# Routing per batch beside the next batch's attention, and other waits at the stage borders, in a one-core decoder layer

### Which function is being tuned?

```python
h = rmsnorm(x, ln1_w)
q, k, v = h @ wq, h @ wk, h @ wv          # 16 query heads, 4 key/value heads of 128
q, k = rope(rmsnorm(q, qnorm_w)), rope(rmsnorm(k, knorm_w))
attn = softmax(causal(q @ k.T / sqrt(128)))
x1 = x + (attn @ v) @ wo
t = rmsnorm(x1, ln2_w)
sig = sigmoid(t @ router_w)
topi = top_k(sig + router_bias, 2)
aff = sig[topi] / sum(sig[topi])
moe = sum over the 2 experts e of  aff * ((silu(t @ wg[e]) * (t @ wu[e])) @ wd[e])
return x1 + moe
```

### Which lines change?

Each batch but the last is routed while the next one is in attention: ScalarE takes the squares and scales the rows between the heads, TensorE makes transposes, logits and ranks between the heads of the output projection, VectorE does the picks there. The norm's weight is applied to the transposed rows. Counts are carried from batch to batch, so that the rows of an expert can be sent before the totals are known: the DRAM buffer for them now has 2048 rows for each of the 8 experts (33.5 MB in place of 10.2 MB), and its zeros are written in the cross attention stage, no longer at the start of self attention. The tile loads find their place by a register. The last batch is routed in the expert stage, where the x1 load stands behind the first two row loads. The wait for the last store of queries and keys moves to the load that reads it, and the wait for the last x1 store to the expert stage. The first key head and the first two query heads come in loads of their own. The hardware loops over batches are unrolled.

```diff
 def slot(t, i, s, left):                      # cross attention, SyncE
+    sp.dma_start(xs_dram[bass.ds(t * XS_STEP, XS_STEP), :].rearrange("(j p) d -> p j d", p=P),
+                 blank[:, :].unsqueeze(1).to_broadcast([P, XS_STEP // P, DIM])).then_inc(blank_out, 16)
     sp.wait_ge(y_ready, t + 2)
...
 # projection, SyncE
-            store_qk(B - 1, CH - 1)
+            store_qk(B - 1, CH - 1, qk_last)
...
 # self attention, SyncE
-                sp.wait_ge(x1_out, (b + 1) * CH * 16)
                 if more:
+                    sp.wait_ge(R.x1_out, (b + 1) * CH * 16)
+                    sp.wait_ge(h2_ready, (b + 1) * CH)
                     load_residual(b + 1)
...
-            load_keys(0)
+            load_keys(0, 0, 1, k_first)
+            load_queries(0, 0, 0, 2, q_first)
             sp.dma_start(ident[:, :], const_dram[:, C_ID:C_ID + P]).then_inc(cst_in, 16)
             sp.dma_start(neg[:, :], const_dram[:, C_NEG:C_NEG + P]).then_inc(cst_in, 16)
+            load_keys(0, 1, KV)
+            load_queries(0, 0, 2, QG)
+            load_values(0)
...
-            sp.wait_ge(blank_set, 1)
-            for j in range(MT):
-                sp.dma_start(xs_dram[j * P:(j + 1) * P, :], blank[:, :]).then_inc(blank_out, 16)
...
 # self attention, TensorE, behind the output projection of head h
+                    if b >= 1:
+                        if h == 1:
+                            turn_rows(b - 1, 0)
+                            turn_rows(b - 1, 1)
+                        elif h == 3:
+                            route(b - 1, 0)
+                            route(b - 1, 1)
+                            turn_rows(b - 1, 2)
+                            turn_rows(b - 1, 3)
+                        elif h == 5:
+                            route(b - 1, 2)
+                            route(b - 1, 3)
+                        elif h == 11:
+                            ranks(b - 1)
...
 # self attention, ScalarE, behind the exponentials of head h
+                    if b >= 1 and 1 <= h < 1 + CH:
+                        square(b - 1, h - 1)
+                    if b >= 1 and 7 <= h < 7 + CH:
+                        scale_rows(b - 1, h - 7)
...
 # self attention, VectorE, behind the split of output head h
+                        elif h == 9:
+                            pick_expert(nc, then, R, r, 0)
+                        elif h == 10:
+                            drop_expert(nc, then, R, r)
+                        elif h == 11:
+                            pick_expert(nc, then, R, r, 1)
+                            nc.vector.tensor_tensor(R.two[:], R.pick[:, 0, R.tiles(r), :], R.pick[:, 1, R.tiles(r), :], ALU.add).then_inc(chosen, 1)
+                        elif h == 13:
+                            dve.wait_ge(ranked, r + 1)
+                            places(nc, then, R, r, counts(1), counts(2))
...
 # expert stage, SyncE
-            for b in range(B):
-                sp.dma_start(x1[:, b * CH:(b + 1) * CH, :], x1_dram[b * SEQ:(b + 1) * SEQ, :].rearrange("(t p) d -> p t d", p=P)).then_inc(x1_in[b], 16)
...
             def load(j):
-                sp.dma_start(xr[:, j % 2, :], xs_dram[j * P:(j + 1) * P, :]).then_inc(xr_got[j % 2], 16)
+                at = sp.value_load(row_i[0:1, j:j + 1], min_val=0, max_val=XS_ROWS - P)
+                sp.dma_start(xr[:, j % 2, :], xs_dram[bass.ds(at, P), :]).then_inc(xr_got[j % 2], 16)
...
+            sp.wait_ge(R.sent, 16 * 2 * TILES)
+            sp.wait_ge(owned, 1)
             load(0)
             load(1)
+            sp.wait_ge(R.x1_out, 16 * TILES)
+            for b in range(B):
+                sp.dma_start(x1[:, b * CH:(b + 1) * CH, :], x1_dram[b * SEQ:(b + 1) * SEQ, :].rearrange("(t p) d -> p t d", p=P)).then_inc(x1_in, 16)
...
 # expert stage, GpSimd
             for j in range(2):
-                for t in range(TILES):
-                    nc.gpsimd.indirect_dma_start(xs_dram, bass.IndirectOffsetOnAxis(slot_i[:, j, t:t + 1], 0), h2[:, t, :], None).then_inc(sent, 16)
+                for i in range(CH):
+                    n = last * CH + i
+                    nc.gpsimd.indirect_dma_start(xs_dram, bass.IndirectOffsetOnAxis(R.row_i[:, j, n:n + 1], 0), R.h2[:, i, :], None).then_inc(R.sent, 16)
```

More of the change, by code:

```diff
@@ L2179, with __init__, sb, tiles @@
 QG = 4
-def self_attention(nc, F, const_dram, xn_dram, qk_dram, v_dram, x1_dram, xs_dram):
+class Route:
+    def __init__(self, nc, ctx):
+        def sb(n, s, d=F32):
+            return ctx.enter_context(nc.sbuf_tensor(f"ro_{n}", s, d))
+        I32 = mybir.dt.int32
+        self.ident, self.upper, self.ones = sb("ident", [P, P]), sb("upper", [P, P]), sb("ones", [P, P])
+        self.x1 = sb("x1", [P, CH, DIM])
+        self.h2 = sb("h2", [P, CH, DIM])
+        sem = semaphores(nc, ctx, "ro")
+        self.x1_out, self.sent = sem("x1_out"), sem("sent")
+        self.hT = sb("hT", [P, 2, KT, P])
+        self.ln2, self.rw, self.rb = sb("ln2", [P, KT]), sb("rw", [P, KT, EXPERTS]), sb("rb", [P, EXPERTS])
+        self.rank, self.first_row = sb("rank", [P, EXPERTS]), sb("first_row", [P, EXPERTS])
+        self.ms, self.rs, self.eps, self.half = sb("ms", [P, CH]), sb("rs", [P, CH]), sb("eps", [P, CH]), sb("half", [P, CH])
+        self.shape = [P, CH, EXPERTS]
+        self.ex, self.key, self.eq, self.two, self.off = (sb(n, self.shape) for n in ("ex", "key", "eq", "two", "off"))
+        self.top = sb("top", [P, CH])
+        self.row = sb("row", [P, 2, CH])
+        self.row_i = sb("row_i", [P, 2, TILES], I32)
+        self.sig, self.place = sb("sig", [P, TILES, EXPERTS]), sb("place", [P, TILES, EXPERTS])
+        self.pick = sb("pick", [P, 2, TILES, EXPERTS])
+        self.count = sb("count", [P, EXPERTS])
+    def tiles(self, r):
+        return slice(r * CH, (r + 1) * CH)
+    def per_expert(self, v):
+        return v.unsqueeze(1).to_broadcast(self.shape)
@@ new lines, in score_keys, with pick_expert @@
+def score_keys(nc, then, R, r):
+    then(nc.vector.tensor_scalar(R.ex[:], R.ex[:], 1.0, None, ALU.add))
+    then(nc.vector.reciprocal(R.sig[:, R.tiles(r), :], R.ex[:]))
+    then(nc.vector.tensor_tensor(R.key[:], R.sig[:, R.tiles(r), :], R.per_expert(R.rb[:, :]), ALU.add))
+def pick_expert(nc, then, R, r, turn):
+    then(nc.vector.tensor_reduce(R.top[:, :], R.key[:], AX.X, ALU.max))
+    then(nc.vector.tensor_tensor(R.eq[:], R.key[:], bc(R.top[:, :], EXPERTS), ALU.is_equal))
+    then(nc.vector.tensor_tensor(R.eq[:], R.eq[:], R.per_expert(R.rank[:, :]), ALU.mult))
+    then(nc.vector.tensor_reduce(R.top[:, :], R.eq[:], AX.X, ALU.max))
+    then(nc.vector.tensor_tensor(R.pick[:, turn, R.tiles(r), :], R.eq[:], bc(R.top[:, :], EXPERTS), ALU.is_equal))
@@ new lines, in drop_expert, with places @@
+def drop_expert(nc, then, R, r):
+    then(nc.vector.tensor_scalar(R.eq[:], R.pick[:, 0, R.tiles(r), :], -1e30, None, ALU.mult))
+    then(nc.vector.tensor_tensor(R.key[:], R.key[:], R.eq[:], ALU.add))
+def places(nc, then, R, r, totals, within):
+    then(nc.vector.tensor_copy(R.off[:, 0, :], R.count[:, :]))
+    for i in range(CH):
+        to = R.off[:, i + 1, :] if i + 1 < CH else R.count[:, :]
+        then(nc.vector.tensor_tensor(to, R.off[:, i, :], totals[:, i, :], ALU.add))
+    then(nc.vector.tensor_tensor(R.place[:, R.tiles(r), :], R.off[:], within, ALU.add))
@@ L2185, in self_attention, with expert_rows @@
+def expert_rows(nc, then, R, r):
+    then(nc.vector.tensor_tensor(R.key[:], R.place[:, R.tiles(r), :], R.per_expert(R.first_row[:, :]), ALU.add))
+    for turn in range(2):
+        then(nc.vector.tensor_tensor(R.eq[:], R.pick[:, turn, R.tiles(r), :], R.key[:], ALU.mult))
+        then(nc.vector.tensor_reduce(R.row[:, turn, :], R.eq[:], AX.X, ALU.add))
+def self_attention(nc, F, R, const_dram, xn_dram, qk_dram, v_dram, x1_dram, xs_dram, qk_last):
     with ExitStack() as ctx:
@@ L2227, in self_attention @@
         y_sum, x1_ready = sem("ysum"), sem("x1")
-        blank_set, blank_out = sem("blank"), sem("blank_out")
+        route_in, set_up, sq_done, eps_added, rs_ready, h2_ready, h_turned, hT_ready, logits, ex_done = (
+            sem(x) for x in ("route_in", "set_up", "sq", "eps_added", "rs", "h2", "h_turned", "hT", "logits", "ex"))
+        step, chosen, ranked, routed = (sem(x) for x in ("step", "chosen", "ranked", "routed"))
+        k_first, q_first = sem("k_first"), sem("q_first")
         block = ctx.enter_context(nc.Block())
@@ L2329, in _, with turn_rows, route, ranks @@
             pe.wait_ge(cst_ready, 1)
-            with pe.Fori(0, B) as b:
+            def turn_rows(r, i):
+                pe.wait_ge(h2_ready, r * CH + i + 1)
+                for k in range(KT):
+                    tr = pe.transpose(Bk[i % 2][:, k * P:(k + 1) * P], R.h2[:, i, k * P:(k + 1) * P], ident[:, :])
+                tr.then_inc(h_turned, 1)
+            def route(r, i):
+                pe.wait_ge(hT_ready, r * CH + i + 1)
+                for k in range(KT):
```

(152 more changed lines are left out.)

233 lines of the change are left out of this document (99 added, 134 removed).

### What does the profiler show before the change?

The page is one execution under the profiler, slowest core; times in us unless marked ns, Lnnn a source line. Parts: engine busy times, 40 slices in busy tenths (PEclk is TensorE's granted clock), DMA queues, the critical chain, the costliest instruction groups (busy, mean ns, idle before and its releaser), DMA issues. The chain is left out here.

```text
span 3610.8 us, 61689 instructions
## 1 busy us (share of the span) xinstructions
PE 3259.4 (90%) x19364; PEld 2612.2 (72%) x19364; DVE 2152.5 (60%) x4607; ACT 1910.1 (53%) x4662; POOL 1600.4 (44%) x3063
## 2 busy tenths in 40 slices
PE   5799999999999999999898898899799999973992
PEld 3688888888888888888786555688567777762441
DVE  5577777767676777777543888555275575621223
ACT  3576767677777767676321777444364454530110
POOL 2677777777777787777310000455330000004103
PEclk8899999999999999999999999999899999976996
DMA  4222222222222222222533000333452112063325
GB/s 114 53 70 65 57 65 72 62 73 65 68 64 69 57 65 69 65 70 71 171 93 117 9 17 18 94 117 101 152 186 82 56 37 93 0 203 134 120 92 162
DMA packets 428055, 302.27 MB, mean 84 GB/s; under 512 B 130896, under 2 KB 348368, under 8 KB 426736
## 3 DMA queue, kind: packets, MB, share of 16 engines
q1 hardware_dynamic: 422768, 283.74, 26.8%
q0 software_dynamic: 5120, 16.78, 1.4%
HBM read 190.75 MB, written 109.71 MB: 83 GB/s over the span
## 5 line engine op out<-in xcount | busy, mean ns | idle before, releaser
L634 PE MATMUL gd_PJ<-xn_lead,gd_w_rest 128*128 128x512 f32 x1024 | 421.3, 411 | 0.0
L634 PE MATMUL gd_PJ<-xn_lead,gd_w_lead 128*128 128x512 f32 x1024 | 403.3, 394 | 0.0
L634 PE MATMUL gd_PJ<-xn_rest,gd_w_lead 128*128 128x512 f32 x1024 | 402.0, 393 | 0.0
L1076 POOL TENSOR_TENSOR gd_T<-gd_T,gd_prod 32x14 f32<-32x14 f32 (+6 forms) x896 | 320.3, 358 | 70.2
L1073 POOL TENSOR_TENSOR gd_prod<-gd_L,gd_T 32x14 f32<-32x14 f32 (+6 forms) x896 | 296.3, 331 | 70.2
L799 DVE SCALAR_TENSOR_TENSOR gd_conv<-gd_pre,gd_cur_a,gd_conv 128x512 f32<-128x512 f32 x384 | 293.7, 765 | 9.8 <-ACT gd_conv L957 3.0
L634 PEld LDWEIGHTS gd_PJ<-xn_lead,gd_w_lead 128*128 128x128 f32 x1024 | 193.7, 189 | 43.5
L634 PEld LDWEIGHTS gd_PJ<-xn_lead,gd_w_rest 128*128 128x128 f32 x1024 | 194.4, 190 | 37.6
L634 PEld LDWEIGHTS gd_PJ<-xn_rest,gd_w_lead 128*128 128x128 f32 x1024 | 194.6, 190 | 35.2
L2641 POOL MEMSET ms_rank<- 128x1 f32 x8 | 0.3, 99 | 485.2 <-POOLq L55 485.2
L2365 ACT ACTIVATE sa_E<-sa_B,sa_nmax 128x512 f32<-128x512 f32 (+3 forms) x256 | 131.7, 526 | 144.7 <-DVE sa_nmax L2439 144.7
(11 more groups left out here) (409 smaller groups left out, 9030.9 us busy)
## 6 DMA issues: line engine op xcount, KB each, us to landing
turned_queries_keys<-f_wq SPq DMA_DIRECT2D x16, 1280.0 KB, 6.0
x_wo<-decay_sums SPq DMA_DIRECT2D x64, 256.0 KB, 3.8
triangles<-gd_Lo SPq DMA_DIRECT2D x64, 256.0 KB, 3.5
gd_W<-turned_image SPq DMA_DIRECT2D x64, 256.0 KB, 2.9
gd_T<-inverse_image SPq DMA_DIRECT2D x64, 256.0 KB, 3.4
gated_outputs<-gd_og SPq DMA_DIRECT2D x64, 256.0 KB, 2.8
go_ogt<-gated_outputs SPq DMA_DIRECT2D x16, 1024.0 KB, 5.9
sa_qT<-turned_queries_keys SPq DMA_DIRECT2D x16, 1024.0 KB, 5.6
```

The costliest lines, as they stand in the source:

```text
L634: mm = pe.matmul(bank, w_parts[wp][:, j, k, :], rhs, start=(k == 0 and wp == 1), stop=(k == KT - 1 and wp + xp == 0))
L1076: nc.gpsimd.tensor_tensor(T16[:, rows, 0:j], T16[:, rows, 0:j], prod[:, rows, 0:j], ALU.subtract).then_inc(solving, 1)
```

### What were the times without the change?

| what | value |
|---|---|
| time of the profiled execution | 3612.63 us |
| its span | 3610.8 us |
| TensorE busy | 3259.4 us (90%) |
| VectorE, ScalarE, GpSimd busy | 60%, 53%, 44% |
| cross attention, add of the first and of the last of 16 tiles | 2023.8 and 2258.3 us |
| TensorE busy, 2940 to 2980 us (attention heads) | 39.90 of 40 us |
| TensorE busy, 3270 to 3300 us (row sends) | 0 of 30 us |
| TensorE busy, 3360 to 3400 us (expert tiles) | 40.00 of 40 us |
| granted TensorE clock, 3240 to 3300 us | 0.50 |
| granted TensorE clock, 3340 to 3400 us | 1.00 |

### What was expected?

The prediction took the serial routing chain between attention and experts, with TensorE mostly idle, as what the change shortens; -75 - 8 + 21 + 4 = -58 us gave 3558 us, range 3538 to 3582.

### Faster or slower?

Run time went down by 1.7%.

The changed kernel takes 3556.2 us (median of 4 runs, 3554.5 to 3557.8) against 3617.8 us before: a ratio of 0.983 (95% interval 0.981 to 0.985), or 62 us less. The profiled executions have spans of 3554.5 and 3610.8 us; the one of the kernel before lies some 5 us under its median, so the traces have 56.3 us to split. Each border in the table is the start of one instruction.

A forecast was written before the change was run, and what follows sets the result against it.

The forecast's parts named there:

- The stretch to the experts shrinks by 75 us: Between attention's last matmul and the first expert tile: first row load issued near 3234 instead of 3309.5, minus 75 us.
- The border to the expert stage, where all engines meet, costs 3 us: Between attention and the expert stage: about 3 us counted before the last batch's routing, which was to be ready near 3227.
- The router work costs TensorE 21 us inside the output projection: In attention's output projection: three batches at 7 us (5 transposes and logits, 1 ranks and bubbles, plus 1), plus 21 us.
- the further 1 us: In the output projection: 1 us per batch added to 5 for transposes and logits and 1 for ranks and bubbles.
- Small first loads and the border wait bring 8 us: Start of self attention: small first key and query loads, no border wait for the last store, minus 8 us.
- The x1 load ahead of the third row load costs 4 us: Start of the expert loop: 4.2 MB of x1 goes ahead of the third row load, plus 4 us.
- The zero fill, three times as large, costs nothing: Cross attention: the fill grows to 33.5 MB but has 15.6 us per cross tile for 2.1 MB, no cost.
- the way to the other side: Cross attention: fill under 100 GB/s delays stores, stage 90 us longer, ending at 3650 us; slower given 0.04.

### Why was the prediction right, and where steps of it missed?

The prediction was 3558 us, 58 us less than before; measured were 3556.2 us, 62 us less, and 56.3 us between the two traces. The main cause of the gain is the routing of three of four batches, and 24 of 32 row sends, leaving the stretch between attention and experts in which TensorE had been almost idle: from the last attention add to the first row transposes of the expert tiles the time fell from 123.8 to 53.1 us. That it is this part is shown by a kernel with the larger zero fill, the small first loads, the moved wait for queries and keys and the unrolled loops, but without the routing move: it took 3607.3 us, with 123.9 us in that stretch. So the routing move brings 51 to 53 us net, the rest of the change about 8 (ratio 0.998). With the arithmetic of the three batches moved and all 32 sends left in the expert stage the kernel took 3573.2 us: about 34 us are the arithmetic's, with the x1 load that no longer stands ahead of it, and 17 us the sends'.

Term by term:

- *The stretch to the experts shrinks by 75 us.* It shrank by 70.7 us. The picture of a weight transfer that ends last and holds back the row load was right: from the first weight load to the first row transposes it took 43.8 us at a DMA share of 1.03, where the forecast comes to 46 (34.5 for the weights, 4 for the sends beside them, the rest for queueing and landing). Counted from that weight load, the last batch's rows had landed after 35.1 us, where the forecast had 36, and the last weights after 43.0. With a quarter of the weights loaded later the tiles began 5.9 us earlier, and then the last batch's routing and sends were the limit.
- *The border to the expert stage, where all engines meet, costs 3 us.* This step failed. From the start of the last add to the first weight load it took 9.3 us; from the last add to the first load of that stage it had been 3.9 us before the change. The forecast gave the hidden sends no price, since GpSimd had been idle in attention. But the third batch is routed in the last batch's output projection, its row numbers come near the end of it, and its eight sends are issued one by one until 3204.7 us of the span, 4 us after the end of the last add; the next stage begins 4.7 us behind that. With the router work inside attention left out the border took 2.2 us, and with only the sends moved to the expert stage 2.1 us: the sends cost 7.1 us there. The wait for the last x1 store that the change took from the border saved only 1.7 us of the border (3.9 to 2.2; a kernel that keeps the wait shows 3.8).
- *The router work costs TensorE 21 us inside the output projection.* Place right, size too high: 16.5 us between the traces, 17.4 us between the kernels with and without that work. The load of the rows for the x1 add, which is late only with that work, was waited for by nobody. From the start of one row to that of the next, 8 transposes hold TensorE for 0.83 us and 16 logits matmuls of 8 columns for 1.70 us, so 5.1 us per batch, where 5 had been estimated; the ranks add about 0.5, and the bubbles and the further 1 us that had been added do not show. The 5 was partly luck: it was reached by taking 3.52 us of transposes and 4.76 us of logits of the kernel before as both at half clock, but the logits row ran at a granted clock of 0.76, and in another batch, at 0.50, the same logits took 7.00 us. VectorE's small steps fitted in, as expected; the batches are 5.4 us longer, with and without sends.
- *Small first loads and the border wait bring 8 us.* They brought 7.2 us in the traces, 5.5 of it between the last store and the first key load, where the wait had stood.
- *The x1 load ahead of the third row load costs 4 us.* TensorE waited 0.9 us for that row load, and the 39 tiles took 1.1 us more. The first two tiles, 13 us, cover nearly all of the 4.2 MB.
- *The zero fill, three times as large, costs nothing.* The 15 cross tiles took 234.4 us, before 234.5. Each piece of 2 MB landed in 7.5 us (median), inside a tile of 15.6 us. So the way to the other side, a slow fill, did not occur.

That the total came closer than its terms is luck: the stretch was 4 us longer than forecast, the router work 4 us cheaper, the x1 load 3 us cheaper.

### What carries over to other kernels?

Work moved out of an idle stretch into a full one is paid again on the full engine: here 17 us inside for 71 us outside. That was a good trade because the same work ran there at about half clock (0.53 granted between 3190 and 3312 us), in series and with waits between its steps. When a stretch is emptied, look for what then ends last (here the weight loads, with the last batch's routing only 6 us behind), as that limits what each further step can bring. And look at the end of the stage that takes the work in: moved work that depends on its last part can come out at the border, on an engine that the profile before shows as idle (here GpSimd, 7.1 us).

### What did the runs show of the hardware?

An indirect send is short in the record and long in effect. Each of the 24 sends in attention shows 0.96 us on GpSimd, with 0.30 us between two, but landed 5.5 us (median) after its issue. The Trainium skill, "Perfetto Trace Analysis", section "DMA Instruction — SWDGE (GPSIMD)", says that such a record ends when the descriptors are made, not when the data has moved; this trace agrees, as the last of these sends has its record end at 3204.7 us and landed at 3207.0. The next stage began 2.4 us behind that landing, 4.7 us behind the record. Whether the border waits for the landing itself was not tried alone.

Sends are slower to land beside other transfers. The kernel with all 32 sends in the expert stage shows both cases, first the sends issued while the weights were moving (3219.7 to 3243.0 us), then the last eight, issued when the weights were through (3250.6 to 3259.4), with the median us from issue to landing:

```profile
expert_rows<-ro_h,ro_row_i POOLq DMA_INDIRECT x19, 6.0
```

```profile
expert_rows<-ro_h,ro_row_i POOLq DMA_INDIRECT x8, 2.7
```

From the third send on GpSimd issued one every 1.27 us in both stretches, so its own time did not change. The Trainium skill, "DMA: Bandwidth & Descriptors", section "SWDGE vs HWDGE vs iDMA", says that each DMA engine serves the queues of the two kinds, those of GpSimd and those of SyncE, in turn; the runs agree in so far as the sends landed in 6.0 us while the weights were still moving, and were not held back until their end.
